# Routed rows that carry their destination, scattered back in token order while the experts run

## The diff under test

Each routed row is 258 elements instead of 256: element 256 holds twice its token's place, element 257 the number of the lower of its two experts. In `experts` VectorE works out the destination of each row (twice the place, plus one where this tile's expert is not the lower one), and GpSimd scatters the tile's result with two indirect DMAs of 128 rows into `y01`, where both results of a token lie side by side; these come in the stead of ScalarE's plain store. Rows that pad a tile point behind the tokens. ScalarE issues the load of a later tile one block later than before. GpSimd's and VectorE's first pair of tiles stands outside their loops. The last nine operations of the tables, which made the packed slots for the gathers, are gone. `combine` reads `y01` with 8 plain loads of 1 MB from SP, and ScalarE issues the stores of the output.

```diff
@@ -1162,6 +1164,10 @@
         eq = self.eq[:, :, :, :]
         then(v.tensor_tensor(eq, self.rank[:, :, :].unsqueeze(2).to_broadcast([P, U, 2, E1]),
                              sl.unsqueeze(3).to_broadcast([P, U, 2, E1]), ALU.is_equal))
+        if lower is not None:
+            then(v.tensor_tensor(self.lower[:, :, :], eq[:, :, 0, :], self.per_expert[:, 1:2, :].to_broadcast([P, U, E1]), ALU.mult))
+            then(v.tensor_reduce(lower, self.lower[:, :, :], AX.X, ALU.add))
+            then(v.tensor_copy(names[0], names[1]))
         then(v.tensor_tensor(eq, eq, top.gates[:, :, :].unsqueeze(2).to_broadcast([P, U, 2, E1]), ALU.mult))
         then(v.tensor_reduce(share[:, ts, :], eq, AX.X, ALU.add))
 
...
@@ -1216,6 +1222,8 @@
         then(v.tensor_tensor(at, at, lim, ALU.min))
         then(v.tensor_copy(self.tile_at[:, :], at))
         assert n[0] == self.TILES_AT
+        if not pack:
+            return
 
         shift = self.small[:, 7, :]
         beyond = self.wide[:, :, :, :].rearrange("p w t e -> p (w t e)")[:, 0:2 * TILES * E1].rearrange("p (t e) -> p t e", e=E1)
...
@@ -2343,23 +2352,24 @@
                 sp.dma_start(big[:, :], a["unseen_factor"]).then_inc(loaded, 16)
                 sp.dma_start(g2[:, :], a["g2_columns"]).then_inc(loaded, 16)
                 pl.load(sp, a)
-                sp.wait_ge(zeroed, 1)
+                sp.dma_start(dest[:, :], a["destinations"]).then_inc(named, 16)
+                sp.dma_start(zero[:, :], a["padding_rows"]).then_inc(named, 16)
+                sp.wait_ge(named, 32)
                 sp.wait_ge(pl.s_table, pl.FREE_AT)
                 for e in range(E1):
                     r = sp.value_load(pl.first_free[0:1, e:e + 1], min_val=0, max_val=E1 * CAP - MT)
-                    sp.dma_start(a["rows0_in"][bass.ds(r, MT), :].rearrange("(p b) d -> p (b d)", b=2), zero[:, :]).then_inc(s_z, 16)
+                    sp.dma_start(a["rows1_in"][bass.ds(r, MT), :].rearrange("(p b) d -> p (b d)", b=2), zero[:, :]).then_inc(s_z, 16)
                 sp.wait_ge(s_z, 16 * E1)
 
             @block.gpsimd
             def _(pool):
-                pool.memset(zero[:, :], 0.0).then_inc(zeroed, 1)
                 pool.wait_ge(loaded, 5 * 16)
 
                 def scatter(k):
                     q = k // U
-                    pool.wait_ge(pl.s_at.sem, pl.s_at.value(q, pl.SLOTS_AT - 1))
+                    pool.wait_ge(pl.s_at.sem, pl.s_at.value(q, 10))
                     for i in range(2):
-                        pool.indirect_dma_start(out=a["rows0_in"],
+                        pool.indirect_dma_start(out=a["rows1_in"],
                                                 out_offset=bass.IndirectOffsetOnAxis(ap=slots[:, k, i:i + 1], axis=0),
                                                 in_=hr[:, k % HR, :], in_offset=None).then_inc(s_sc.sems[q % (HR // U)], 16)
 
...
@@ -2504,7 +2514,13 @@
                 def placed(q):
                     top.gate(dve, q)
                     dve.wait_ge(top.s_g.sem, top.s_g.value(q, 0))
-                    pl.vector(dve, q, ranks, q, slots, share)
+                    old = q - HR // U
+                    if old >= 0:
+                        dve.wait_ge(s_sc.sems[old % (HR // U)], s_sc.value(old // (HR // U)))
+                    if q == 0:
+                        dve.wait_ge(named, 32)
+                    at = q * U % HR
+                    pl.vector(dve, q, ranks, q, slots, share, (hr[:, at:at + U, D], dest[:, q * U:(q + 1) * U]), hr[:, at:at + U, D + 1])
 
                 def extremes(t):
                     k2 = t.k % 2
...
@@ -2728,7 +2744,10 @@
         scales_of = sb("ex_all_scales", [P, E1, 2 * FB], F32)
         sc = sb("ex_scales", [P, 2, 2 * FB], F32)
         g2 = sb("ex_g2", [P, KD], F32)
-        xin = sb("ex_rows", [P, 2, 2, D], F32)
+        xin = sb("ex_rows", [P, 2, 2, RW], F32)
+        expert = sb("ex_tile_expert", [P, MTILES], F32)
+        df = sb("ex_destination", [P, 2, 2], F32)
+        di = sb("ex_destination_rows", [P, 2, 2], I32)
         xh = sb("ex_xh", [P, 2, KD, MT], F16)
         xl = sb("ex_xl", [P, 2, KD, MT], F16)
         sil = sb("ex_silu", [P, SL, MT], F32)
...
@@ -2792,11 +2808,35 @@
                     nc.gpsimd.tensor_tensor(ul[:, j % SL, :], uu[:, j % SL, :], uh[:, j % SL, :], ALU.subtract)\
                         .then_inc(s_ul.sem, 1)
 
-                with pool.Fori(0, PAIRS) as c:
+                def scatter(c, i, b):
+                    if b == 0:
+                        pool.wait_ge(bk.drained(("y", i)), bk.n_out(c, ("y", i)))
+                        pool.sem_inc(core.pool_waits, 1)
+                        if i or not isinstance(c, int) or c:
+                            pool.wait_ge(s_yo[1 - i], (c + i) * 32)
+                            pool.sem_inc(core.pool_waits, 1)
+                    pool.indirect_dma_start(out=a["y01"], out_offset=bass.IndirectOffsetOnAxis(ap=di[:, i, b:b + 1], axis=0),
+                                            in_=yo[:, i, b, :], in_offset=None).then_inc(s_yo[i], 16)
+
+                def pair(c, first=False):
                     for j in range(NJ):
                         low(c, j)
+                        if j in (1, 2) and not first:
+                            scatter(c - 1, 1, j - 1)
+                        if j in (FB + 2, FB + 3):
+                            scatter(c, 0, j - FB - 2)
+
+                pair(0, True)
+                with pool.Fori(1, PAIRS) as c:
+                    pair(c)
                 for j in range(FB):
                     low(PAIRS, j)
+                    if j in (1, 2):
+                        scatter(PAIRS - 1, 1, j - 1)
+                for b in range(2):
+                    scatter(PAIRS, 0, b)
+                pool.wait_ge(s_yo[0], 32 * (PAIRS + 1))
+                pool.wait_ge(s_yo[1], 32 * PAIRS)
 
             @block.scalar
             def _(act):
...
@@ -2805,14 +2845,12 @@
                     tile = act.value_load(tile_at[0:1, n:n + 1] if isinstance(n, int) else tile_at[0:1, bass.ds(n, 1)],
                                           min_val=0, max_val=E1 * CAPT - 1)
                     act.dma_start(xin[:, i, :, :].rearrange("p b d -> p (b d)"),
-                                  a["tiles0_in"][bass.ds(tile, 1)].rearrange("a p n -> (a p) n")).then_inc(s_x.sems[i], 16)
-
-                def store(c, i):
-                    tile = act.snap(2 * c + i) if not isinstance(c, int) else 2 * c + i
-                    act.wait_ge(bk.drained(("y", i)), bk.n_out(c, ("y", i)))
+                                  a["tiles1_in"][bass.ds(tile, 1)].rearrange("a p n -> (a p) n")).then_inc(s_x.sems[i], 16)
+
+                def following(c, i):
+                    act.wait_ge(s_df.sem, s_df.value(c, i))
                     act.sem_inc(act_waits, 1)
-                    act.dma_start(a["tiles_out"][bass.ds(tile, 1)].rearrange("a p n -> (a p) n"),
-                                  yo[:, i, :, :].rearrange("p b d -> p (b d)")).then_inc(s_yo[i], 16)
+                    load(c + 1, i)
 
                 def turn(c, i):
                     act.wait_ge(bk.full(("x", i)), bk.n_full(c, ("x", i)))
...
@@ -2840,29 +2878,21 @@
                         block_of(c, j)
                         for at, dc, i in TURNS:
                             if j == at:
-
                                 turn(c + dc, i)
-                                if not last:
-                                    load(c + dc + 1, i)
-                        if j == STORE[0]:
-                            store(c, 0)
-                        if j == STORE[1] and not first:
-                            store(c - 1, 1)
+                            if j == at + 1 and not last:
+                                following(c + dc, i)
 
                 load(0, 0)
                 load(0, 1)
                 act.wait_ge(s_all, 32)
                 turn(0, 0)
-                load(1, 0)
+                following(0, 0)
                 pair(0, first=True)
                 with act.Fori(1, PAIRS - 1) as c:
                     pair(c)
                 pair(PAIRS - 1, last=True)
                 for j in range(FB):
                     block_of(PAIRS, j)
-                    if j == STORE[1]:
-                        store(PAIRS - 1, 1)
-                store(PAIRS, 0)
 
             @block.vector
             def _(dve):
...
@@ -2872,6 +2902,10 @@
                         last = nc.vector.scalar_tensor_tensor(xl[:, i, kd, :], bk.tile(("x", i))[:, kd * MT:(kd + 1) * MT],
                                                               g2[:, kd:kd + 1], xh[:, i, kd, :], ALU.mult, ALU.subtract)
                     last.then_inc(bk.drained(("x", i)), 1)
+                    n = 2 * c + i
+                    at = expert[:, n:n + 1] if isinstance(n, int) else expert[:, bass.ds(n, 1)]
+                    nc.vector.scalar_tensor_tensor(df[:, i, :], xin[:, i, :, D + 1], at, xin[:, i, :, D], ALU.not_equal, ALU.add)\
```

(108 more changed lines are left out.)

1 line of the change is left out of this document (removed).

## The computation

```python
h = hidden_states + o @ qgroup(w_o).T
hn = rms(h, g2).reshape(T, D)                      # T = 4096, D = 256
probs = jax.nn.softmax(hn @ w_gate.T, axis=-1)
tv, ti = jax.lax.top_k(probs, TOPK)                # TOPK = 2 of E = 8
tv = tv / jnp.sum(tv, axis=-1, keepdims=True)
rw = jnp.zeros((T, E), hn.dtype).at[jnp.arange(T)[:, None], ti].set(tv)
moe = jnp.zeros((T, D), hn.dtype)
for e in range(E):                                 # FFN = 896
    up = jax.nn.silu(hn @ qgroup(w1[e]).T) * (hn @ qgroup(w3[e]).T)
    moe = moe + rw[:, e:e + 1] * (up @ qgroup(w2[e]).T)
return h + moe.reshape(B, S, D)
```

## The kernel as it stood

| what | value |
| --- | --- |
| median of the timed runs | 2411.36 us |
| the profiled execution, its span | 2412.72 us, 2410.8 us |
| PE, DVE, ACT, POOL busy | 72%, 62%, 56%, 55% of the span |
| `experts`, 2000 to 2200 us: PE, DVE, ACT, POOL busy | 187.5, 71.0, 96.5, 67.4 us of 200, granted PE clock 1.00 |
| low half on GpSimd in `experts` (L2792) | 273 times, 669 ns each |
| results taken out of the accumulator (L2896) | 39 times, 688 ns each |
| first gather of `combine` starts, last one ends | 2323.8 us, 2404.3 us |
| last weighted add of `combine` starts | 2406.4 us |

### One profiled run, no edit

The page is one execution under the profiler, slowest core; times in us unless marked ns, Lnnn a source line. Parts: engine busy times, 40 slices in busy tenths (PEclk is TensorE's granted clock), DMA queues, the critical chain, the costliest instruction groups (busy, mean ns, idle before and its releaser), DMA issues. The chain is left out here.

```text
span 2410.8 us, 51808 instructions
## 1 busy us (share of the span) xinstructions
PE 1747.7 (72%) x17030; PEld 1340.3 (56%) x17031; DVE 1497.8 (62%) x3281; ACT 1356.2 (56%) x3466; POOL 1321.9 (55%) x1483
## 2 busy tenths in 40 slices
PE   2889996555547746785289888888659999999940
PEld 1567674333336634564156666666448888878830
DVE  3777773888976667777577888788433333333333
ACT  2667662466646656763378777777424444444420
POOL 5556464386854478861266677777523333333356
PEclk9999997677768868997599999999879999999975
DMA  3766551513345541202000000000074111111124
GB/s 118 202 167 175 154 143 25 207 51 134 133 161 189 199 152 44 78 19 83 9 1 1 10 19 18 15 19 14 35 261 159 44 35 35 44 35 35 39 74 148
DMA packets 145941, 209.82 MB, mean 87 GB/s; under 512 B 78176, under 2 KB 104928, under 8 KB 139488
## 3 DMA queue, kind: packets, MB, share of 16 engines
q1 hardware_dynamic: 120704, 149.24, 19.5%
q0 software_dynamic: 13824, 37.77, 4.9%
q10 hardware_dynamic: 11232, 20.45, 2.5%
HBM read 109.84 MB, written 97.57 MB: 86 GB/s over the span
## 5 line engine op out<-in xcount | busy, mean ns | idle before, releaser
L2792 POOL TENSOR_TENSOR ex_ul<-ex_u,ex_uh 128x256 f16<-128x256 f32 x273 | 182.7, 669 | 377.6 <-ACT ex_uh L2836 377.6
L2888 DVE SCALAR_TENSOR_TENSOR ex_u<-ex_silu,ex_scales,bank 128x256 f32<-128x256 f32 x273 | 130.8, 479 | 228.1 <-ACT ex_silu L2831 197.8
L2836 ACT CAST ex_uh<-ex_u 128x256 f16<-128x256 f32 x273 | 110.5, 405 | 209.3 <-DVE ex_u L2888 197.9
L988 POOL TENSOR_SCALAR ew_stage<-ew_stage,ew_lowest,ew_highest 128x128 f32<-128x128 f32 x216 | 188.1, 879 | 40.7 <-ACT ew_stage L980 29.7
L2831 ACT ACTIVATE ex_silu<-bank,ex_scales 128x256 f32<-128x256 f32 x273 | 129.3, 474 | 66.4 <-PE bank L221 50.1
L219 PE MATMUL bank<-ex_weights,ex_uh 128*128 x546 | 149.0, 273 | 24.2 <-POOL ex_ul L2792 24.1
L2952 PE MATMUL bank<-ex_xh,ex_weights 128*128 128x256 f16 x546 | 149.7, 274 | 14.9 <-issue 5.6
L2953 PE MATMUL bank<-ex_xl,ex_weights 128*128 128x256 f16 x546 | 149.3, 273 | 0.0
L219 PE MATMUL bank<-ex_xh,ex_weights 128*128 128x256 f16 x546 | 149.2, 273 | 0.0
L220 PE MATMUL bank<-ex_xl,ex_weights 128*128 128x256 f16 x546 | 149.1, 273 | 0.0
L221 PE MATMUL bank<-ex_xh,ex_weights 128*128 128x256 f16 x546 | 149.1, 273 | 0.0
(11 more groups left out here) (467 smaller groups left out, 6350.5 us busy)
## 6 DMA issues: line engine op xcount, KB each, us to landing
qr<-a_qr SPq DMA_DIRECT2D x32, 1024.0 KB, 4.9
ew_stage<-in_L_ffn_w SPq DMA_DIRECT2D x24, 896.0 KB, 6.2
wx<-ew_turned SPq DMA_DIRECT2D x8, 2240.0 KB, 10.1
ex_weights<-wx SPq DMA_DIRECT2D x8, 2240.0 KB, 8.8
a_srel<-qr SPq DMA_DIRECT2D x64, 256.0 KB, 4.8
f_xn<-routed_rows SPq DMA_DIRECT2D x39, 256.0 KB, 2.9
expert_rows_out<-f_silu_and_u SPq DMA_DIRECT2D x39, 256.0 KB, 2.2
ex_rows<-routed_rows ACTq DMA_DIRECT2D x39, 256.0 KB, 2.7
```

Source lines behind the costliest of these rows:

```text
L988: self.core.nc.gpsimd.tensor_scalar(x, x, self.col(self.lo, j)[:, g:g + 1], self.col(self.hi, j)[:, g:g + 1], ALU.max, ALU.min).then_inc(s ...
L2792: nc.gpsimd.tensor_tensor(ul[:, j % SL, :], uu[:, j % SL, :], uh[:, j % SL, :], ALU.subtract)\
L2888: nc.vector.scalar_tensor_tensor(uu[:, j % SL, :], sil[:, j % SL, :], sc[:, j // FB, FB + j % FB:FB + j % FB + 1], bk.tile(("p", j))[:, MT ...
```

## Expected

GpSimd's one-by-one gathers were taken to bound the kernel where the change acts most, the last phase. Sum: 2411 - 39 + 5 + 3 + 2 - 3 = 2379, stated as 2378 us, range 2360 to 2400 us.

## On the chip

Change in run time: -1.2%.

The changed kernel takes 2382.34 us (median of 4 runs, 2376.81 to 2383.69) against 2412.93 us before (4 runs, 2410.53 to 2416.67): ratio 0.9876, 95% interval 0.9857 to 0.9894, so 25 to 35 us faster. The prediction was 2378 us, range 2360 to 2400. The profiled execution took 2376.81 us, its span is 2374.7 us.

A forecast was written before the change was run, and what follows sets the result against it.

The forecast's parts named there:

- The main cause: Last phase: eight plain loads replace 64 GpSimd gathers; first load to end of span 48 us instead of 87, about 39 us gone.
- the rate of transfers: Last phase: at the 250 to 306 GB/s of the expert weights' loading, 12.6 MB need about 42 us.
- The scatters fit GpSimd's idle time: Experts: 78 scatters of 1.05 us each fill GpSimd's 1.31 us waits almost exactly; 5 us of new stalls.
- The rival: Experts: scatters do not fit the gap, each holds up the chain 0.7 us, 55 us, about 2427 us; slower at 0.07.
- The end of the experts: End of the experts: the last two scatters land later than the single store did, by some 3 us.
- The router phase: Three small VectorE operations more per chunk cost perhaps 2 us; nine table operations fewer at its end gain perhaps 3 us.
- The store's issue leaves ScalarE, which was not the limit: Experts: ScalarE no longer issues the stores; as it was not the limit, no gain was counted.

## Afterwards

### Why the prediction came out right in total, and wrong in its terms

**The main cause: right, its size too small.** The kernel before ended with 64 indirect gathers that GpSimd issued one per 1.25 us, 80 us in a row (2323.8 to 2404.0 us; the table of times before gives 2404.3 for the end of the last one, 0.3 us too late), while VectorE waited. Eight plain loads took their place, and the last phase went from 87.6 to 38.8 us, 48.8 us less. That it is the issue on GpSimd, and not where the rows lie, was shown by reading the token-ordered results with 64 gathers again: the phase took 87.9 us and the whole kernel 2436.9 us, slower than before the change. The prediction had put this gain at 39 us, by a phase of 48 us. The term that was off is the rate of transfers: 300 GB/s was taken from the stretch that loads the experts' weights, so 12.6 MB were to need 42 us. Loads and stores together moved 379 to 401 GB/s in this phase, so about 32 us, and not they but VectorE's 64 adds, 29.4 us in a chain at 0.46 us from one to the next, set the length. The Trainium skill, "DMA: Bandwidth & Descriptors", section "Specifications", gives a ceiling of 435 GB/s for the fabric; the measured 401 lies under it.

**The scatters fit GpSimd's idle time: right, better than predicted.** In the experts' phase, one scatter (0.98 us and a gap) in a wait of GpSimd of 1.3 us was to cost 5 us of stalls in all. With all 78 scatters left out the part from first to last SiLU took 538.9 us, with them 539.0. The rival, in which each holds up the chain by 0.7 us, did not happen. Still this part is 3.3 us longer than before the change (535.8 us), and the scatters are not the reason. About 0.7 us of it fall in the first pair of tiles, and then each pair takes 27.80 us instead of 27.67. What is left of the change there are VectorE's two small operations per tile, ScalarE's load of rows one block later with its wait for the destinations, and the first pair of tiles outside two loops. Which of them it is was not tried; that ScalarE's idle time before its SiLUs that the trace puts on no other engine is 34.0 us instead of 13.5 would fit the load.

**The end of the experts: the landing right, a drain missing.** The prediction gave 3 us for two scatters that land later than one store. From the last SiLU to GpSimd's clear of the semaphores, which ends the phase, it went from 6.7 to 15.9 us, 9.2 us more. The last landing was seen 9.0 us after the start of that SiLU instead of 6.2, so the 3 us were 2.8. The other 6.4 us are a drain of GpSimd at the end of the block, which came after its wait for the last scatter was over and before which no engine may go on; without indirect transfers in the phase it took 0.77 us. It is not a rest of data in flight: with the last tile stored plainly, and the last scatter issued 6.2 us ahead of the drain instead of 2.6, it took 6.8 us, only alongside other work, and the end shrank to 9.2 us. What it goes by in these traces is the number of indirect transfers in the phase: the part of it behind the end of GpSimd's last instruction is 2.7 us after 32, 5.3 after 64, 6.4 after 78, 7.3 after 128. The prediction has no term for it. The profile's groups by line do not count such sequencer work, but it could be read in the kernel before, 5.28 us at the end of the router phase. GpSimd passed its wait for the last landing 1.5 us after the last scatter instruction ended. The Trainium skill, "DMA: Bandwidth & Descriptors", section "Anatomy of one DMA", puts the fixed cost of a transfer from GpSimd at about 2.0 us, mostly completion; from the start of that scatter to the passed wait this trace shows 2.5 us for 128 KB.

**The router phase: wrong in sign.** In the phase ahead of the experts, which computes the second attention and routes the rows, three VectorE operations more per chunk were put at 2 us, nine table operations fewer at 3 us gained, together 1 us gained. The phase became 8.3 us longer (579.4 to 587.7 us). With the rows' names written once, instead of by three operations in each of 8 chunks, it took 580.1 us. So 24 operations of 0.17 to 0.19 us, each followed by a wait for itself, cost about 7.5 us. They take VectorE 5.3 us with their gaps; where the other 2 us arise was not traced. In this phase VectorE is busy three quarters of the time (432.8 of 576 us before), and PE's wait for VectorE's output of the attention (`b_ol`) rose from 41.0 to 45.3 us. The nine dropped operations gained nothing that shows: without them, and with the names written once, the phase was not shorter than before (580.1 against 579.4 us). They had run while GpSimd still scattered and SyncE still filled the padding. The Trainium skill, "VectorE: DVE Perf Modes", section "Rules for kernel authors", advises to cut the count of chained operations; the trace agrees, at about 0.3 us per operation.

**Another missing term: the first load of rows.** The change dropped two semaphore increments of SyncE that had served the stores. That put the first 2240 KB of weights 0.08 us ahead of the first 258 KB of rows instead of 0.08 us behind, the rows landed after 9.3 us instead of 2.9, and the first SiLU came 3.1 us later. With the two increments put back, 2.6 us of this came back in the trace (18.0 to 15.4 us from the clear of the semaphores to the first SiLU); 0.5 us stay open.

**"The store's issue leaves ScalarE, which was not the limit": not contradicted for the kernel before, wrong for the changed one.** Taking the stores from ScalarE gained nothing that shows: the part between the SiLUs was 535.8 us with them and 539.0 without. But the change had moved ScalarE's loads into the blocks where its stores had stood. With plain stores issued by ScalarE again, right behind these loads, ScalarE stood still for 1.6 to 1.7 us at such a place and the part grew by 15 us, to 553.9 us; the kernel took 2392.35 us.

In sum the prediction had -39 + 5 + 3 + 2 - 3 = -32 us; the traces show -48.8 + 3.3 + 9.2 + 8.3 + 3.1 = -24.9 us. A gain 10 us too small was set off by losses 17 us too small: that the total came out is luck. The medians moved by 30.6 us; the 5.7 us between were not traced. They are no more than the traces differ in the two first phases, which the change does not touch and which took 1111 to 1129 us.

### What to carry to other kernels

Row-wise indirect transfers cost GpSimd about 1.25 us per 128 rows of 1 KB here, wherever the rows lie, so issue them where GpSimd idles and let the phase that waits for them read plainly. Before adding small operations to an engine, ask whether others wait for it in that phase: 24 operations of 0.2 us took back a sixth of this gain. And a barrier behind a phase with indirect transfers costs a drain on GpSimd, here 2.7 us after 32 of them and 6.4 after 78, which is cheap only if other engines still work meanwhile.

### What the runs showed of the hardware that was not expected

- GpSimd's drain at the end of a phase grew with the number of its indirect transfers: the part of it behind the end of GpSimd's last instruction was 2.7 us after 32, 5.3 after 64, 6.3 after 76, 6.4 after 78, 7.3 after 128, and 0.1 without any. It comes after the waits for the landings, and did not shrink when the last transfer lay 6, 66 or 209 us back.
- Two transfers issued 0.08 us apart by two engines: 258 KB behind 2240 KB landed after 9.3 us, ahead of it after 2.9 us. Side by side their queues moved 110 and 108 packets in 5 us, of 2 KB and of about 17 KB on average.
- Plain loads and stores together moved 379 to 401 GB/s on one core, with nothing computed on GpSimd, PE and ScalarE.
- A load and a store issued back to back by ScalarE (0.35 and 0.37 us) left a hole of 1.67 us between two of its activations.
